# Six DMA-fed steps in the second half of a CIN tower, and a tower load in three parts behind them

### Which function is being tuned?

```python
e = jnp.stack([tbl_0[ids[:, 0]], ..., tbl_23[ids[:, 23]]], axis=1)   # (512, 24, 16)
def _cin_forward(X0, Ws):                  # three layers of 64
    Xk = X0
    outs = []
    for W in Ws:
        Wr = W.reshape(F_, H_prev, W.shape[1])
        Xk = jnp.einsum('bfd,bhd,fho->bod', X0, Xk, Wr)
        outs.append(Xk.sum(axis=2))
    return jnp.concatenate(outs, axis=1)
z = _cin_forward(e, (W0, W1, W2)).reshape(512, -1)
h = jnp.concatenate([z, dense_ctx], axis=1)
h = jnp.maximum(h @ W_top1 + b_top1, 0.0)  # 208 -> 512
h = jnp.maximum(h @ W_top2 + b_top2, 0.0)  # 512 -> 256
y = h @ W_top3                             # 256 -> 1
```

### What does the change do?

`PE_STEPS` goes from (12, 8) to (12, 6): steps 6 and 7 of the second half are now fed by the broadcast reads as well, so there are 6 reads of 256 KB in place of 4, and 4 matmuls fewer. `SPREAD_AT`, `LAYER2_AT` and `GRAM_AT` place TensorE's other work anew. The tower's load no longer waits for the last gather; it follows the broadcast reads on the same queue and is split into W2 (384 KB), `top1z` (256 KB) and the rest (832 KB). TensorE waits for W2 ahead of layer 3, and for the other two behind it.

```diff
-PE_STEPS = (12, 8)
+PE_STEPS = (12, 6)
...
-SPREAD_AT = {i: (i + 4,) for i in range(FH + 4)}
-LAYER2_AT = {6: (), 7: (6,), 8: (7,), 9: (8,), 10: (9,), 11: (10,), 12: (11,), 13: (12,), 14: (), 15: (13,), 16: (14, 15), 17: (16, 17)}
+SPREAD_AT = {i: (i + 4,) for i in range(FH + 2)}
+LAYER2_AT = {6: (), 7: (6,), 8: (7,), 9: (8,), 10: (9,), 11: (10,), 12: (11,), 13: (12,), 14: (13,), 15: (14,), 16: (15,), 17: (16, 17)}
...
-TURN_AT, GRAM_AT = FH + 2, FH + 5
+TURN_AT, GRAM_AT = FH + 2, FH + 4
...
+        w2_in = sem("w2_in")
...
-            sp.wait_ge(gathered_last[1], 16)
-            sp.dma_start(tower[:, :], a["tower"][:, :]).then_inc(tower_in, 16)
-            sp.dma_start(top1z[:, :], a["top1z"][:, :]).then_inc(top1z_in, 16)
 
             sp.wait_ge(xf_stored, 16)
             for i, t in enumerate(range(PE_STEPS[1], FH, 2)):
...
+            sp.dma_start(tower[:, 0:T_Z3], a["tower"][:, 0:T_Z3]).then_inc(w2_in, 16)
+            sp.dma_start(top1z[:, :], a["top1z"][:, :]).then_inc(top1z_in, 16)
+            sp.dma_start(tower[:, T_Z3:], a["tower"][:, T_Z3:]).then_inc(tower_in, 16)
...
             pe.wait_ge(prod_done, len(STEPS))
-            pe.wait_ge(tower_in, 16)
-            pe.wait_ge(top1z_in, 16)
+            pe.wait_ge(w2_in, 16)
             pe.wait_ge(z1_done, CHUNKS)
...
             layer3(1)
+            pe.wait_ge(top1z_in, 16)
+            pe.wait_ge(tower_in, 16)
             for hg in range(HG):
                 pe.wait_ge(z2_done[hg], 2)
```

### What did one profiled run look like?

One profiled execution on the slowest core, in us unless ns is written; L12 is line 12 of the kernel. 1 busy time (PEld: TensorE's weight loads), 2 busy tenths in 40 slices (PEclk: granted clock), 3 DMA queues, 4 the chain that ended last, 5 costly groups with the idle time before them and its releaser, 6 DMA issues.

```text
span 48.8 us, 863 instructions; the slowest of 8 cores (46.8 to 48.8 us)
## 1 busy us (share of the span) xinstructions
PE 31.4 (64%) x325; PEld 21.0 (43%) x325; DVE 23.6 (48%) x56; ACT 14.2 (29%) x37; POOL 21.0 (43%) x34
## 2 busy tenths in 40 slices
PE   0000000000007999999999999999999999899920
PEld 0000000000002454258555566557669889599700
DVE  2010020467992002999996834999999002400220
ACT  0001839023001902320009829204206122412010
POOL 1057777777777778879830000698100000000000
PEclk9999999999999999999999999999999999999997
DMA  0006989510000010028996205997000000000000
GB/s 0 8 4 137 274 180 207 209 32 7 7 7 7 7 7 7 0 48 303 311 360 180 87 0 191 188 295 178 13 0 13 0 0 0 0 0 0 0 0 0
DMA packets 1935, 3.99 MB, mean 82 GB/s; under 512 B 546, under 2 KB 1123, under 8 KB 1804
## 3 DMA queue, kind: packets, MB, share of 16 engines
q1 hardware_dynamic: 1184, 3.55, 26.5%
q10 hardware_dynamic: 364, 0.30, 2.8%
q0 software_dynamic: 384, 0.10, 2.2%
HBM read 3.89 MB, written 0.05 MB: 81 GB/s over the span
## 4 chain that ended last, share of the span: by engine, by line
PE 63%; DMA 16%; DVE 11%; ACT 3%; issue 2%; SPq 1%; DVEq 0%
PE banks L332 21%; DMA w0rows_sb<-w0rows 13%; PE banks L325 11%; PE banks L298 8%; PE banks L367 6%; PE banks L288 4%; DMA lookup_sb<-lookup 4%; PE banks L357 3%; PE banks L374 2%; PE banks L346 2%; PE banks L455 2%; ACT w0other_sb L471 2%; DVE xs_sb L188 2%; DVE xt_sb L537 1%; DVE xs_sb L183 1%
## 5 line engine op out<-in xcount | busy, mean ns | idle before, releaser
L234 POOL DMA_INDIRECT emb_sb<-tables,rows_sb x12 | 11.8, 982 | 5.9 <-issue 3.4
L550 DVE TENSOR_TENSOR prod_sb<-banks,x_sb 128x512 f32<-128x512 f32 x20 | 12.6, 684 | 2.1 <-PE banks L325 2.1
L332 PE MATMUL banks<-prod_sb,w_sb 128*64 128x256 f32 x96 | 12.9, 379 | 0.0
L288 PE MATMUL banks<-xt_sb,sel_sb 128*64 128x512 bf16 (+1 forms) x9 | 2.4, 459 | 15.0 <-DVE xt_sb L537 15.0
L332 PEld LDWEIGHTS banks<-prod_sb,w_sb 128*64 128x64 f32 x96 | 7.3, 137 | 3.0
L325 PE MATMUL banks<-xt_sb,spread_sel_sb 128*64 128x512 bf16 x40 | 8.1, 431 | 0.0
L288 PEld LDWEIGHTS banks<-xt_sb,sel_sb 128*64 128x64 bf16 (+1 forms) x9 | 0.6, 113 | 15.5 <-issue 15.2
L258 POOL TENSOR_TENSOR xdiag_sb<-x0t_sb,cf_sb 128x768 f32<-128x768 f32 x2 | 3.0, 1510 | 6.2 <-ACT x_sb L471 6.0
L471 ACT ACTIVATE x_sb<-banks 64x256 f32<-64x256 f32 (+1 forms) x10 | 3.2, 337 | 7.1 <-PE banks L332 4.0
L475 ACT ACTIVATE sq_sb<-banks 128x512 f32<-128x512 f32 x6 | 3.2, 593 | 4.3 <-PE banks L288 4.3
L298 PE MATMUL banks<-sq_sb,w0p_sb 128*64 128x256 f32 x24 | 4.3, 510 | 0.0
(11 more groups left out here) (60 smaller groups left out, 35.9 us busy)
## 6 DMA issues: line engine op xcount, KB each, us to landing
tower_sb<-tower SPq DMA_DIRECT2D x1, 1216.0 KB, 7.6
xspread_sb<-xf_dram SPq DMA_DIRECT2D x4, 256.0 KB, 4.7
w0rows_sb<-w0rows SPq DMA_DIRECT2D x1, 384.0 KB, 6.2
w_sb<-w SPq DMA_DIRECT2D x1, 384.0 KB, 7.2
top1z_sb<-top1z SPq DMA_DIRECT2D x1, 256.0 KB, 7.8
w0in_sb<-w SPq DMA_DIRECT2D x1, 192.0 KB, 3.9
emb_sb<-tables,rows_sb POOLq DMA_INDIRECT x12, 2.5
sel_sb<-sel ACTq DMA_DIRECT2D x1, 102.0 KB, 4.5
```

The source lines that it names most:

```text
L234: nc.gpsimd.indirect_dma_start(out=emb[:, u, D * f:D * (f + 1)], out_offset=None, in_=a["tables"][:, :], in_offset=bass.IndirectOffsetOnAx ...
L288: last = nc.tensor.matmul(banks[first:first + cols, pair_banks[u][k], :], sel[:, C_PAIR + PR * k + first:C_PAIR + PR * k + first + cols], ...
L332: last = nc.tensor.matmul(x2_ps[u][H * c:H * c + H, :], w1[:, t, :], prod[:, u, t, HALF * c:HALF * (c + 1)], start=False, stop=(t == FH - ...
L550: nc.vector.tensor_tensor(prod[:, u, t, :], x, x1[:, u, :], ALU.mult).then_inc(prod_done, 1)
```

### What were the times without the change?

| | |
|---|---|
| time, median of 3 runs | 50.46 us (50.26 to 55.61) |
| profiled execution: time, span of its slowest core | 50.61 us, 48.8 us |
| spans of the 8 cores | 46.8 to 48.8 us |
| TensorE busy | 31.4 us (64%), 325 matmuls |
| VectorE / ScalarE / GpSimd busy | 23.6 / 14.2 / 21.0 us |
| mean granted clock of TensorE | 0.994 to 1.000 on every core |
| share of the chain that ended last | TensorE 63%, DMA 16%, VectorE 11%, ScalarE 3% |
| products from PSUM, from SBUF | 20 and 4, 684 ns each |
| tower load, top1z load | 1216 KB in 7.6 us, 256 KB in 7.8 us from issue to landing |
| broadcast reads | 4 of 256 KB, median 4.7 us from issue to landing |

### Faster or slower?

The edit cost 3.5% of the run time.

| | before | changed |
|---|---|---|
| time, median | 50.46 us (50.26 to 55.61, 3 runs); 51.96 us in one more run, beside the changed kernel | 52.34 us (51.75 to 56.92, 4 runs) |
| ratio | 1 | 1.035, 95% interval 1.018 to 1.052 |
| the same kernels measured again, side by side | 50.45 us (50.37 to 50.74, 7 runs) | 52.40 us (51.44 to 52.64, 4 runs) |

The ratio is that of the runs within 1.5% of their kernel's fastest: 50.26 and 50.46 us before, 51.75 to 52.40 us changed. The change costs some 1.8 us (3.5%) where 0.4 was to be saved.

What follows compares the result with a forecast made beforehand. TensorE was taken to bound the kernel where the change acts; 50.46 - 0.43 gave about 50.0 us, with reads and tower landing in time. Expected was 50.1 us, range 49.7 to 50.8.

Steps and rivals of the forecast that it cites:

- the saving: TensorE's chain, second half: two steps' spreads removed, 0.22 us each, 0.43 us in all, everything behind them earlier by that.
- VectorE's last product: Second half: ends at 37.83, about 2 us ahead of its matmul; after the change still 1.2 us ahead (38.99).
- the tolerance: Before the last layer-2 matmuls: last pair of reads wanted at 36.7 us, TensorE forgiving another microsecond.
- the landing of the third pair: Broadcast reads, second half: six reads of 256 KB, 1.57 MB, begin to move near 29.3 and end near 36.7 us.
- The term of 7.4 us for the reads: DMA of the six broadcast reads: 1.57 MB at 213 GB/s, moving from near 29.3 to near 36.7 us.
- The rate: Broadcast reads of the kernel before: 213 GB/s over four slices, taken for all six reads.
- The strongest rival: Whole DMA queue at 213 GB/s: 3.08 MB end at 43.8, 0.8 us late, plus tail: 51.3 us; no separate chance given.

### Why was the prediction wrong?

**What was right: the saving.** The two steps' spreads were put at 0.43 us of TensorE's time. Where the last pair came early enough, with the tower's load moved ahead of the reads, a core stored its output 20.61 us after the store of the features into DRAM; before the change it was 21.04 or 21.05 us on seven of the eight cores. That is 0.43 us to the digit. One reading was off without harm: VectorE's last product was said to end about 2 us ahead of the matmul that reads it, and the chain gives 39.88 - 0.43 - 37.83 = 1.6 us; the 1.2 us that the sum uses fit that.

**What was right: the tolerance.** The last pair was said to be wanted at 36.7 us, with another microsecond forgiven by TensorE; that is 9.6 us after the first read is issued (28.06). Call the landing the time from that issue until VectorE could start on the last pair, and the end the time from the store of the features to that of the output. Across the kernels with six reads, the end follows the landing one for one once it is late: landing 9.28 us, end 20.61 us; landing 10.20 us, end 21.22 us; landing 11.25 us, end 22.29 us. So the full saving needs a landing by 9.6 us, and at 10.0 us the saving is used up. One core with a landing of 9.52 us ended at 20.85 us; its last layer-2 matmuls ran through without a wait, as on the core with 20.61 us, so its 0.24 us arose earlier.

**The step that failed: the landing of the third pair.** "Six reads of 256 KB, 1.57 MB, then end near 36.7" put it 8.6 us after the first issue. It came after 10.7 us (median, 10.0 to 11.3), at or past the point where the change breaks even. That is the main cause: **the last pair of broadcast reads lands too late, and TensorE, which never waited at this point before, waits for it**. The term of 7.4 us for the reads (1.57 MB at 213 GB/s) was mis-sized: in the traces' packets, from the first read packet to the last, it is 8.4 us (median of seven cores, 7.7 to 9.1; 9.06 on core 6). And 0.9 us more pass behind the last packet until VectorE starts, a tail for which the prediction put nothing. Together these are nearly all of the 2.1 us. The first pair's packets took 3.3 us, the second's 2.2 us (512 KB, some 240 GB/s) and the third's 3.0 us.

The error has two parts, and the runs part them. With the tower's load ahead of the reads, and nothing behind them, the third pair landed after 9.8 us (9.3 to 10.7): 1.2 us later than forecast, and the kernel took 50.88 us, ratio 1.006 (0.9985 to 1.014): six reads with nothing behind them give nothing and cost nothing that can be told. With the tower behind them they landed another 0.9 us later, and that turned the change into 52.3 us. With the tower's load behind four reads, the other half of the change alone, the kernel took 50.50 us, ratio 0.998 (0.991 to 1.005), as there the schedule has slack. The loss belongs to the two halves together: six reads use up the slack, and the load behind them then costs its delay in full.

**What could have been read before.** The rate came from one core's trace. The cores' own timelines of the kernel before, core 3 and core 4, show VectorE waiting for the second pair already:

```profile
27.63 2.79 SPq L225 DMA_DIRECT2D xspread_sb<-xf_dram  x4
...
36.63 1.29 DVE L550 TENSOR_TENSOR prod_sb<-xspread_sb,x_sb 128x512 f32<-128x512 f32 x2 [0.31 <-DMA xspread_sb<-xf_dram]
```

```profile
27.50 2.41 SPq L225 DMA_DIRECT2D xspread_sb<-xf_dram  x4
...
35.84 1.30 DVE L550 TENSOR_TENSOR prod_sb<-xspread_sb,x_sb 128x512 f32<-128x512 f32 x2 [0.81 <-DMA xspread_sb<-xf_dram]
```

The second pair landed 9.00 and 8.34 us after the first issue, both with TensorE still behind, so that it cost next to nothing (ends of 21.04 and 21.12 us) and left no trace in the chain. The second pair's packets were through 2.3 and 2.8 us after the first pair's there; another such pair on top gives 11.3 and 11.1 us, and 10.96 and 11.14 us were then measured on these cores. The core whose trace was used had the quickest reads of all: a median of 4.7 us from issue to landing, against 4.9 to 5.8 on the others.

**The strongest rival was the wrong one.** The prediction feared the tower's rest coming late at the end (43.8 us against 43.0 wanted). On core 6 of the changed kernel it was issued at 32.95 us and took 9.0 us, 41.95, while the last layer-3 group ended at 44.09; no wait for it shows. What harm the tower did, it did to the reads ahead of it, not by its own lateness.

**What stays open: where a part of the 0.9 us comes from.** One part arises where the two transfers meet. In the packets of the changed kernel, W2's first ones start 1.2 to 1.6 us before the last read's end, so the two run side by side at the seam. The third pair's packets were through 3.0 us after the second's there (median) against 2.7 us with the tower ahead, and VectorE could start 0.9 us behind the last of them against 0.5 us. That is some 0.6 us. With four reads the same shows: the second pair's packets were through 2.5 us after the first's in the kernel before and 3.0 us with the tower behind, where the slack hid it. The other part is in the first pair, whose packets take about 3.3 us in the changed kernel and 2.7 us with the tower ahead. But a load queued behind is not what slows that pair: with the tower issued only once the first pair had landed (51.77 us), it took 3.2 us, and in the kernel before, whose tower had landed 0.2 to 2.4 us before the first read was issued, 3.4 us. So the quick first pair is the exception, in the one execution profiled with the tower some 7 us ahead. Whether that distance, the traffic of other cores or chance made it quick was not tried.

**How fast a read over half the partitions is.** On core 6 a pair of these reads went at some 240 GB/s and the tower at 414 to 444 with the engines equally busy. The Trainium skill (SBUF — State Buffer, "Door 1: The DMA port swizzle") says that partitions 0 to 63 reach only 8 of SBUF's 16 DMA ports, at an estimate 8 x 27.2 = 218 GB/s. The rates here agree in kind (240 against 218, a tenth above it). With three reads over all 128 partitions in place of six over 64, a packet of 4 KB took 159 ns (median) against 271 ns, and the second pair's packets were through 6.2 us after the first issue against 7.1 us. But W2's packets then started 0.7 to 2.6 us before the last read's end, the third pair's packets took 3.6 us against 3.0 us, and the last pair still landed after 9.1 to 10.3 us on seven cores. So part of what the height gave went again at the seam with the tower; three such reads with the tower ahead were not tried.

### What carries over to other kernels?

A transfer that isn't on the chain can have used up its slack already: before giving it half as much again, read on every core when its last consumer had to wait for it, and count from issue to landing rather than bytes over the rate of a busy slice. A load put behind urgent reads on the same queue need not be free for these reads: here the last pair landed 0.9 us later than with the load well ahead, and some 0.6 us of that arose where the two meet. Half-changes that are each harmless can lose together, when one takes the slack that the other needs.

### What did the runs show of the hardware?

A core that waits for the late pair may pay again through TensorE's clock. In a second profiled execution of the changed kernel, core 5 (us, PE busy, PEld, DVE, ACT, POOL, granted clock, DMA share, GB/s):

```profile
36.00:37.00 1.00, 0.46 (x6) 0.07 (x4) 0.82 (x2) 0.00 (x0) 0.00 (x0) 1.00 1.01 267
...
38.00:39.00 1.00, 0.18 (x2) 0.00 (x0) 0.48 (x1) 0.00 (x0) 0.00 (x0) 1.00 1.01 389
39.00:40.00 1.00, 0.73 (x4) 0.37 (x6) 0.81 (x2) 0.00 (x0) 0.00 (x0) 0.69 0.86 354
40.00:41.00 1.00, 1.00 (x8) 0.57 (x8) 0.00 (x0) 0.00 (x0) 0.00 (x0) 0.50 0.16 56
...
43.00:44.00 1.00, 1.00 (x24) 0.84 (x20) 0.13 (x2) 0.45 (x2) 0.00 (x0) 1.00 0.00 0
```

TensorE was busy 0.46 and 0.18 of two of these microseconds, the granted clock then fell to 0.50 (1.2 of 2.4 GHz) and came back by 43 us. The core's end was 24.22 us, 1.3 us more than its landing (11.91 us) alone makes by the one-for-one rule above. On core 1 of the first execution TensorE was busy 0.58, 0.00 and 0.59 of three microseconds from 38 us on, the clock was at 0.50 from 42.3 us to the end, and the core's end was 27.60 us (landing 12.05 us). But on core 2 of the second execution it was busy 0.32, 0.53, 0.73 and 0.82 of four microseconds, and the clock stayed at 1.00. So idle time does not bring the fall on each time, and that it is the cause was not tested.
